# Splitting the weight pieces of the first shared block in another order

## The edit

In the attention, pieces 4 and 5 are split earlier, and piece 6 (`EARLY_FC`) is loaded once the last product of probabilities and values is done and split at the end. In the shared stage piece 7 is loaded ahead of the constants and the others behind them. Pieces 7 and 8 are split before the first step, and in step m piece m+3 between the silu (or the gated product) and the rounding (or the remainder). The rounding of the gated products of pieces 6 and 7 in the first block waits for the projection that last read the slot, not for projection m-2. The attention's part of the diff is cut to its added and moved lines.

```diff
@@ closing of the attention, SyncE
+                        if u == UNITS - 1:
+                            sp.wait_ge(s_pv, NT)
+                            piece(EARLY_FC)
...
@@ closing of the attention, ScalarE
                     PTc(jj, q, 2, 1)
+                    piece(4, done)
                     hidden(2)
...
                     router(jj, q, 1)
+                    piece(5, done)
                     gated(3)
                     exp(jj, q, 3, 0)
-                    piece(4, done)
...
                     gated(4)
-                    piece(5, done)
...
                     mixT(jj, q, 3)
+                    act.wait_ge(s_wo, NT)
+                    piece(EARLY_FC, done)
                     hidden(5)
@@ closing of the attention, VectorE
                     product(2)
+                    piece(4)
                     oT(jj, q, 2)
...
                     norm(jj, q, 3, 1)
-                    piece(4)
                     remainder(3)
+                    piece(5)
 
                     oT(jj, q, 3)
-                    piece(5)
...
                     turn_router(jj, q, 3)
+                    piece(EARLY_FC)
@@ shared stage, SyncE
-                for m in range(EARLY_FC, KS):
-                    piece(m)
+                piece(EARLY_FC + 1)
...
+                for m in range(EARLY_FC + 2, KS):
+                    piece(m)
@@ shared stage, ScalarE
-                piece(EARLY_FC)
                 act.activation(sg[:], lg[:, :, E], ACT.Exp, scale=-1.0).then_inc(s_exp, 1)
                 act.wait_ge(s_step, 2)
                 act.activation(tmp[:], prob[:], ACT.Exp).then_inc(s_exp, 1)
+                piece(EARLY_FC + 1)
+                piece(EARLY_FC + 2)
...
-                        if is_block(ii, p, 0) and m + 1 < KS:
-                            piece(m + 1)
                         act.wait_ge(s_fc, n + 1)
                         positive(act, s_hlo, n - 1)
                         act.activation(hid[j][:], F1[j][:], ACT.Silu).then_inc(s_silu, 1)
                         if m == KS - 1 and nxt is not None:
                             split_x(*nxt, range(1))
+                        if is_block(ii, p, 0) and m + 3 < KS:
+                            piece(m + 3)
                         act.wait_ge(s_h, n + 1)
-                        positive(act, s_pj, n - 1)
+                        free = m - EARLY_FC + 1 if is_block(ii, p, 0) and m < EARLY_FC + 2 else n - 1
+                        positive(act, s_pj, free)
                         act.activation(held(ii, p, m)[0], hid[j][:], ACT.Copy).then_inc(s_hhi, 1)
```

More of the change, by code:

```diff
@@ L160, in stage_attention @@
         s_xfst, s_xfTst = sem("xf_stored"), sem("xfT_stored")
-        s_piece = [sem(f"early_piece_loaded{i}") for i in range(EARLY_FC)]
+        s_piece = [sem(f"early_piece_loaded{i}") for i in range(EARLY_FC + 1)]
         s_fcg = sem("early_fc_group")
@@ L1111, in stage_shared @@
         s_const = sem("s2_const")
-        s_praw = [sem(f"s2_piece_raw{i}") for i in range(EARLY_FC, KS)]
+        s_praw = [sem(f"s2_piece_raw{i}") for i in range(EARLY_FC + 1, KS)]
         s_xraw = [sem(f"s2_x_raw{i}") for i in range(UNITS)]
@@ L1171, in piece @@
                 def piece(m):
-                    sp.dma_start(raw[:, m, :], a["shared_w"][m]).then_inc(s_praw[m - EARLY_FC], 16)
-                for m in range(EARLY_FC, KS):
-                    piece(m)
+                    sp.dma_start(raw[:, m, :], a["shared_w"][m]).then_inc(s_praw[m - EARLY_FC - 1], 16)
+                piece(EARLY_FC + 1)
                 consts = ((ones, a["ones"]), (before, a["before"]), (starts, a["starts"]), (tno, a["tno"]), (tok, a["tok"]))
@@ L1211, in piece @@
                 def piece(m):
-                    act.wait_ge(s_praw[m - EARLY_FC], 16)
+                    act.wait_ge(s_praw[m - EARLY_FC - 1], 16)
                     act.activation(w_hi[:, m, :], raw[:, m, :], ACT.Copy).then_inc(s_phi, 1)
```

## The computation

```python
x = x + attn(cond(x, ...), Wq, Wk, Wv, Wo)
xf = cond2(x, ..., weights).reshape(-1, 512)
probs = softmax(xf @ gate_w.T); top_p, top_i = top_k(probs, 2)
...
s1 = xf @ shared_fc1.T            # 1408 wide
s2 = xf @ shared_fc2.T
shared = silu(s1) * s2 @ shared_proj.T
y = y + sigmoid(xf @ shared_gate_w.T) * shared
```

## The kernel as it stood

| | before |
|---|---|
| time, median of 3 runs (lowest to highest) | 1936.22 us (1934.16 to 1938.24) |
| the profiled execution, its span | 1936.46 us, 1934.6 us |
| TensorE (PE) busy | 1853.4 us, 96% |
| VectorE (DVE) busy | 855.8 us, 44% |
| ScalarE (ACT) busy | 596.6 us, 31% |
| GpSimd (POOL) busy | 514.3 us, 27% |
| granted TensorE clock, mean | 0.985 |

### Profiler output for the unedited kernel

How to read it: one execution, slowest core, us unless ns; L and a number is a source line. 1 busy time by engine, 2 the same in 40 slices (tenths; PEclk the granted TensorE clock), 3 DMA queues, 4 the chain that set the end, 5 groups by cost and what they waited for, 6 DMA issues and landing times. The chain is left out here.

```text
span 1934.6 us, 35129 instructions
## 1 busy us (share of the span) xinstructions
PE 1853.4 (96%) x12124; PEld 1554.8 (80%) x12125; DVE 855.8 (44%) x1464; ACT 596.6 (31%) x1073; POOL 514.3 (27%) x611
## 2 busy tenths in 40 slices
PE   7899999999999986799999999999999999999997
PEld 6677787787877765688888888888879999999996
DVE  5686867768677743442121212222233333332321
ACT  4333434434344631111111111111223333333332
POOL 3350432504325000035620000000004444444442
PEclk9999999999999998899999999999999999999999
DMA  5022222222223432102020101011126555544443
GB/s 167 26 70 66 82 66 63 63 68 81 66 63 100 134 109 72 65 1 66 1 68 1 65 0 65 0 66 36 76 88 156 123 121 120 122 84 79 78 82 45
DMA packets 75565, 140.40 MB, mean 73 GB/s; under 512 B 16866, under 2 KB 25954, under 8 KB 75330
## 3 DMA queue, kind: packets, MB, share of 16 engines
q1 hardware_dynamic: 57474, 101.52, 16.0%
q0 software_dynamic: 17984, 37.38, 11.0%
HBM read 86.10 MB, written 52.83 MB: 72 GB/s over the span
## 5 line engine op out<-in xcount | busy, mean ns | idle before, releaser
L1289 PE MATMUL pt<-x_hi,s_w_hi 128*128 128x512 f32 x656 | 257.9, 393 | 24.7 <-DVE s_w_lo L1461 24.7
L1697 PE MATMUL pu<-s_w_hi 128*128 (+1 forms) x781 | 273.2, 350 | 6.4 <-issue 4.9
L1699 PE MATMUL pu<-s_w_hi,s_w_lo 128*128 (+1 forms) x781 | 266.5, 341 | 0.0
L1698 PE MATMUL pu<-s_w_lo,s_w_hi 128*128 (+1 forms) x781 | 265.9, 340 | 0.0
L1291 PE MATMUL pt<-x_hi,s_w_lo 128*128 128x512 f32 x656 | 257.2, 392 | 0.0
L1290 PE MATMUL pt<-x_lo,s_w_hi 128*128 128x512 f32 x656 | 257.1, 392 | 0.0
L1483 DVE TENSOR_TENSOR hidden<-hidden,pt 128x512 f32<-128x512 f32 x82 | 56.3, 687 | 418.5 <-ACT hidden L1235 418.5
L1235 ACT ACTIVATE hidden<-pt 128x512 f32<-128x512 f32 x82 | 49.0, 597 | 465.9 <-PE pt L1291 465.9
L1289 PEld LDWEIGHTS pt<-x_hi,s_w_hi 128*128 128x128 f32 x656 | 124.5, 190 | 51.9 <-DVE s_w_lo L1461 26.0
L1697 PEld LDWEIGHTS pu<-s_w_hi 128*128 128x128 f32 x781 | 146.8, 188 | 18.6 <-issue 8.3
L1699 PEld LDWEIGHTS pu<-s_w_hi,s_w_lo 128*128 128x128 f32 x781 | 147.1, 188 | 8.8
(11 more groups left out here) (252 smaller groups left out, 3622.8 us busy)
## 6 DMA issues: line engine op xcount, KB each, us to landing
e_raw<-in_expert_w SPq DMA_DIRECT2D x14, 704.0 KB, 5.9
s_w_raw<-in_shared_w SPq DMA_DIRECT2D x11, 768.0 KB, 5.8
x<-in_x SPq DMA_DIRECT2D x32, 256.0 KB, 3.6
x_rows<-x SPq DMA_DIRECT2D x32, 256.0 KB, 2.0
xf_rows<-xf SPq DMA_DIRECT2D x64, 128.0 KB, 2.4
xf_T<-xfT SPq DMA_DIRECT2D x32, 256.0 KB, 2.7
rows<-xf_T SPq DMA_DIRECT2D x32, 256.0 KB, 3.9
x1s<-x_rows SPq DMA_DIRECT2D x32, 256.0 KB, 4.7
```

The lines of the kernel that those rows point to most:

```text
L1289: pe.matmul(out, lh, rh, start=first, stop=False)
L1697: pe.matmul(out, lh, w_hi[:, w], start=first, stop=False)
L1698: pe.matmul(out, lh, w_lo[:, w], start=False, stop=False)
L1699: return pe.matmul(out, ll, w_hi[:, w], start=False, stop=last)
```

## A guess before measuring

TensorE was taken to bound the kernel, its waits lying on the path; 31.5 + 3.5 - 1.5 = 33.5 us saved gave 1903 us, between 1896 and 1911 us.

## On the chip

Change in run time: -1.8%.

The changed kernel took 1901.96 us (median of 4 runs, 1899.32 to 1903.06), the kernel before 1936.86 us (median of 4, 1934.16 to 1938.24). The ratio is 0.982, with a 95% interval of 0.9802 to 0.9837: 1.8% faster.

A forecast was written before the change was run, and what follows sets the result against it.

The forecast's parts named there:

- What bounds there: First shared block: TensorE's three waits for a weight piece's remainder, 24.7 us in all, 11.0 us at the longest, go.
- The low clock behind each wait: First shared block, 740 to 800 us: some 7 us gained from time in which the granted clock was low (mean 0.80).
- two reasons side by side: Shared block: piece 8's rounding sits behind a slot wait idling 10.40 us; VectorE's half of piece 9 behind six routing instructions.
- The end of the attention: Attention: splitting piece four earlier removes a 3.5 us wait; splitting piece six at the end costs 1.5 us in the sum.
- The cost at the border: Attention's end: piece six is split after the last router reduction, and the block's end can wait 1.75 us on VectorE.
- The way to slower: Early splits hold up the last softmax and attention's end, stalls move to products behind routing: about 1941 us; slower 0.02.
- shared term: First shared block: 60 us shrink to an estimated 28.5 us, 31.5 us gained from waits and low clock.
- attention term: Attention's end: 3.5 us gained from piece four's earlier split, less 1.5 us for piece six's split, net 2 us.

## Afterwards

### Why the prediction was right

The forecast was 1903 us, between 1896 and 1911 us, and the kernel took 1901.96 us, against 1936.86 us before. The main cause of the gain is the place of the weight splits in the order of ScalarE and VectorE (a split makes the rounded part of a weight piece on ScalarE and its remainder on VectorE). TensorE waited three times in the first block of the shared stage for the remainder of a weight piece, for 3.95, 11.01 and 9.77 us. With the splits ahead of the roundings, the remainders and the routing, it waits there no more, and the block takes 59.52 us in place of 90.18 us.

**What bounds there.** The forecast took TensorE's waits at their full length, as idle time on the path that sets the end. That held: 24.73 us of idle time went, and with the shared stage's part of the change alone, 31.5 us of the kernel's time.

**The low clock behind each wait.** The forecast added some 7 us, from the count of matmuls in 60 us (131) and the rate of the stretch before (46 in 10 us). It was 5.93 us. The surplus comes from that rate: 46 counts every matmul that overlaps the 10 us, while from start to start they are 0.227 us apart, at which the 131 take 29.7 us and not 28.5 us, and the term would have been 5.5 us. The low clock can be seen matmul by matmul: before the stall of 3.95 us they began 0.23 us apart, and after it 0.43 us, until 751.46 us (timeline of TensorE, kernel before):

```profile
743.13 0.39 PE L1291 MATMUL pt<-s_w_hi,xa_lo 128*128 128x512 f32 x1
747.47 0.50 PE L1289 MATMUL pt<-x_hi,s_w_hi 128*128 128x512 f32 x1 [3.95 <-DVE s_w_lo L1461]
747.81 0.51 PE L1290 MATMUL pt<-x_lo,s_w_hi 128*128 128x512 f32 x1
748.11 0.63 PE L1291 MATMUL pt<-x_hi,s_w_lo 128*128 128x512 f32 x1
748.54 0.63 PE L1289 MATMUL pt<-x_hi,s_w_hi 128*128 128x512 f32 x1
...
751.46 0.39 PE L1290 MATMUL pt<-x_lo,s_w_hi 128*128 128x512 f32 x1
751.69 0.40 PE L1291 MATMUL pt<-x_hi,s_w_lo 128*128 128x512 f32 x1
```

Ten starts took 3.99 us there; at 0.227 us each, the spacing ahead of the stall, they take 2.27 us. The same count gives 1.6 us behind the stall of 11.01 us and 2.0 us behind that of 9.77 us, 5.3 us of the 5.93 us. The two levels are 1.2 and 2.4 GHz. The Trainium skill, "TensorE: Matmul & The Clock Gate", section "Wait — 56ns, not 53.3ns?", gives 426.7 ns from start to start at 512 columns at the low level and 215.7 ns at the high one. The low one agrees with the 0.43 us of this trace; at the high one these matmuls are 11 ns slower than the page says, and the trace decides.

**Which part of the change.** The forecast gave two reasons side by side: the order on the two other engines, and ScalarE's wait for a slot (one of six buffers for gated products) that was long free. The runs sort them. With the slot wait freed alone the kernel took 1919.09 us against 1937.21 us, 18.1 us less (in the profiled execution some 1.6 us of it is not due to the freed wait: the first matmuls of the stage ran at a higher clock); its third stall stayed at 9.78 us. With the whole change but the slot wait put back it took 1903.13 us, and the block grew by only 1.89 us. So the freed wait matters as long as the splits stand behind it, and hardly once they stand ahead; the change without the freed wait brings 28.8 of the block's 30.66 us (90.18 - 61.41). ScalarE and VectorE run what they are given one after the other, so a wait in the rounding holds up the split that follows it. The Trainium skill says that these queues are strict FIFO ("PSUM — Partial Sum Buffer", section "Engine vs sequencer instructions"); the trace agrees, since in the kernel before VectorE starts the split of piece 9 at 766.73 us, 0.04 us after the routing instruction ahead of it ends, though ScalarE's half was done at 759.92 us. This split is the one that TensorE waited for longest, 11.01 us from 757.53 us on, and both causes are in it: ScalarE's half began behind a rounding that the slot wait held up until 757.92 us, though its product had been ready since 748.01 us, and VectorE's half behind 7.5 us of routing (759.19 to 766.69 us). ScalarE's rows, kernel before:

```profile
757.92 0.63 ACT L1240 ACTIVATE h_hi<-hidden 128x512 fp32r<-128x512 f32 x1 [11.81 <-PE pt L1291]
758.45 1.47 ACT L1213 ACTIVATE s_w_hi<-s_w_raw 128x1536 fp32r<-128x1536 f32 x1
```

**The end of the attention.** The forecast had 3.5 us for the wait that the earlier split of piece four removes, less 1.5 us for the split of piece six at the end, net 2 us. It brought 4.89 us, and the attention's part alone made the kernel 5.5 us faster. The term was too small because the forecast left out two things. One is the low clock behind that wait: the six matmuls after it took 2.41 us from start to start, against 1.36 us at 0.227 us each. The other is a wait for ScalarE's copy of the turned mix, which fell from 1.55 to 0.22 us when the split of piece five no longer stood ahead of that copy; it was 1.03 to 1.60 us in the three profiled kernels with the old end of the attention and 0.21 to 0.22 us in the three with the new one. TensorE's rows, two of the kernel before and then one of the changed kernel:

```profile
692.95 0.50 PE L605 MATMUL ps<-x_hi,s_w_hi 128*128 128x512 f32 x1 [3.48 <-DVE s_w_lo L848]
701.53 0.43 PE L733 MATMUL ps_ox<-xfT,gate 128*32 128x128 f32 x8 [1.55 <-ACT xfT L437]
```

```profile
693.52 0.43 PE L738 MATMUL ps_ox<-xfT,gate 128*32 128x128 f32 x8 [0.22 <-ACT xfT L440]
```

The cost at the border was sized well: the wait of the first projection for the new stage rose from 0.61 to 2.28 us, by 1.67 us. It was 2.28 us in each kernel that splits piece six at the attention's end and 0.61 us in each of the others.

**The way to slower.** The forecast's rival was that the early splits hold up the attention's end and that the stalls only move to the products behind the routing. The attention's part alone made the kernel faster, with 1.67 us of hold-up at the border. The stalls did not move in the changed kernel; with the slot wait put back one did, with 1.6 us.

**The sum.** 31.5 + 3.5 - 1.5 = 33.5 us were forecast. The traces show 30.66 us for the block and 4.89 us for the attention, 35.55 us together: a shared term 0.8 us too large and an attention term 2.9 us too small. That the profiled executions differ by 34.20 us, nearer to the forecast, is luck: the rest of the program took back 1.35 us through clocks that the forecast did not speak of.

### What to carry to other kernels

When a fast engine waits for an operand that a half-idle engine makes, look at what stands ahead of that instruction in the idle engine's order: here VectorE had ample time (44% busy), and the splits came late only because they stood behind an instruction with a wait and behind work that nobody needed yet. Moving the producer ahead makes the wait harmless, while shortening the wait uncovers the next one in the line. Price such a stall with the slow matmuls that may follow it, and look for a new wait at the end of the stage into which work was moved.

### What the runs showed of the hardware

The clock after a short wait did not come out the same each time. At one wait near 645 us, ahead of all that the change moves, the granted clock of the stretch from 640 to 650 us was 0.83 in five of the six profiled executions and 1.00 in the changed kernel's; TensorE was busy for the same 7.8 us. In rows, the kernel before and then the changed kernel:

```profile
640.00:650.00 10.00, 7.75 (x126) 6.10 (x125) 7.88 (x11) 8.20 (x13) 0.00 (x0) 0.83 0.33 97
```

```profile
640.00:650.00 10.00, 7.77 (x131) 6.32 (x130) 7.88 (x11) 8.52 (x14) 0.00 (x0) 1.00 0.33 110
```

The changed kernel was 1.48 us ahead at the mix that follows, 1.37 us of it gained behind this wait. At the entry to the routed experts it went the other way: TensorE idled for 3.16 us in the same two waits in both kernels, but the granted clock there was 1.00 before and 0.85 in the changed kernel, with 84 and 70 matmuls in the same 16.84 us of busy time. The 14 missing ones are 2.8 us at 0.20 us each, about what the rest of the program took longer. The kernel before, then the changed kernel, both 620 us behind the start of the second block:

```profile
1427.31:1447.31 20.00, 16.84 (x84) 13.99 (x83) 6.07 (x13) 4.23 (x6) 2.33 (x5) 1.00 0.37 135
```

```profile
1390.28:1410.28 20.00, 16.84 (x70) 13.94 (x70) 5.18 (x10) 2.34 (x5) 1.15 (x2) 0.85 0.36 135
```

So one to three microseconds of a difference between two profiles can come from this alone.

How long the wait was doesn't settle it. In the first block the waits of 1.14 us (slot wait freed alone) and 1.58 us (slot wait put back) left the matmuls behind them 0.23 to 0.24 us apart, but for the first, while those behind the waits of 3.95, 9.77 and 11.01 us were 0.43 us apart. Yet the first projection of the shared stage comes in the kernel before and with the slot wait freed alone behind the same waits, of 1.32 and 0.61 us, and the next matmuls began 0.43 us apart in the one and 0.23 us apart in the other; nine of these steps took 3.73 and 2.13 us. The kernel before, then the slot wait freed alone:

```profile
717.13 0.67 PE L1289 MATMUL pt<-s_w_hi,h_hi 128*128 128x512 f32 x1 [0.61 <-PEq L248]
717.60 0.63 PE L1290 MATMUL pt<-s_w_lo,h_hi 128*128 128x512 f32 x1
718.03 0.63 PE L1291 MATMUL pt<-s_w_hi,h_lo 128*128 128x512 f32 x1
```

```profile
717.08 0.47 PE L1290 MATMUL pt<-s_w_hi,h_hi 128*128 128x512 f32 x1 [0.61 <-PEq L248]
717.39 0.40 PE L1291 MATMUL pt<-s_w_lo,h_hi 128*128 128x512 f32 x1
717.62 0.39 PE L1292 MATMUL pt<-s_w_hi,h_lo 128*128 128x512 f32 x1
```
